# Splitting three weight matrices later, computing the bias products earlier, and sharing the initial semaphore counts five ways

### What does this kernel compute?

```python
x = x + 0.5 * ffn(layernorm(x), ...)      # block 0
x = x + attn(layernorm(x), ...)           # state-space layer
x = x + 0.5 * ffn(layernorm(x), ...)      # block 1

def ffn(x, ...):                          # x: (2, 2048, 256); 2 layers
    for l in range(2):
        h = shift_token(x)
        q, k, v = split(h @ wqkv[l])
        q, k = rotary_xpos(l2norm(q) * qs[l], l2norm(k) * ks[l])
        x = x + local_attention(q, k, v) @ wo[l]      # 8 heads, window 128
        h = shift_token(x)
        h = normalize(h) * ln_g[l] + ln_b[l]
        a, g = split(h @ w1[l] + b1[l])
        x = x + (a * gelu(g)) @ w2[l] + b2[l]
    return x
```

### What does the change do?

VectorE takes part in setting the initial counts: it sets every ninth (17 semaphores), the four other engines two ninths each (34 or 35 in place of 38 or 39). TensorE runs `bias_rows(0)` before it waits for the end of the input norm, as soon as w1 and the constants have been loaded. VectorE's splits of wo, w1 and w2 and `bias_out(0)` move from before `xT_low` to after `kT_out` of the first window, in both blocks (the bias part in block 0 alone). The copy of the constants now comes before `bias_out(0)`, so the bias columns are copied once more behind it.

```diff
         def start_counts(engine, part):
-            for nme in names[part::4]:
+            for nme in names[part::9] + (names[part + 4::9] if part < 4 else []):
                 engine.sem_inc(S[nme], START)
             engine.sem_inc(started, 1)
-            engine.wait_ge(started, 4)
+            engine.wait_ge(started, 5)
...
             def stack(b):            # TensorE
-                if b == 0:
-                    bias_rows(0)
                 pe.wait_ge(S["wqkv_ready"], START + 2 * b + 1)
...
+            if 0 in blocks:
+                pe.wait_ge(S["const_done"], START + 1)
+                bias_rows(0)
             pe.wait_ge(S["const_done"], START + 3)
             for b in blocks:
                 stack(b)
...
         def _(dve):
-            dve.wait_ge(started, 4)
+            start_counts(dve, 8)
...
             def stack(b):            # VectorE
-                if b == 0:
-                    bias_out(0)
                 V_.tensor_copy(small[:], small_raw[:, 0, :]).then_inc(S["small_done"], 1)
                 lo_qkv(2 * b + 1)
-                lo_o(2 * b + 1)
-                lo_1(2 * b + 1)
-                lo_2(2 * b + 1)
                 xT_low(66 * b)
                 sum_squares(65 * b, 1)
                 rope_products(65 * b, 0, 1, "mulk")
...
                 kT_out(65 * b, 0)
+                lo_o(2 * b + 1)
+                lo_1(2 * b + 1)
+                lo_2(2 * b + 1)
+                if b == 0:
+                    bias_out(0)
+                    V_.tensor_copy(small[:, B1A:SMALL], small_raw[:, 0, B1A:SMALL])
                 for j in range(QW):
                     step(b, 0, j, False)
```

### What did one profiled run look like?

One profiled execution on the slowest core, in us unless ns is written; L12 is line 12 of the kernel. 1 busy time (PEld: TensorE's weight loads), 2 busy tenths in 40 slices (PEclk: granted clock), 3 DMA queues, 4 the chain that ended last, 5 costly groups with the idle time before them and its releaser, 6 DMA issues.

```text
span 3493.7 us, 75295 instructions
## 1 busy us (share of the span) xinstructions
PE 3058.5 (88%) x22910; PEld 2610.3 (75%) x22910; DVE 2553.4 (73%) x7737; ACT 2161.8 (62%) x5127; POOL 1903.1 (54%) x1954
## 2 busy tenths in 40 slices
PE   1899999999999998477878776999999889999998
PEld 1688888888888888355555545888888778888887
DVE  3677777777777776588888886777777776777775
ACT  1577878777877776222222225777777777777775
POOL 1466666655566665244444444655665555555655
PEclk9999999999999999788888888999999999999999
DMA  5111111111111111100000003011111110111111
GB/s 178 63 35 37 39 33 33 43 33 33 33 36 33 42 37 42 41 20 20 21 20 20 20 27 126 28 34 35 41 34 37 33 34 30 37 33 37 37 33 43
DMA packets 177056, 138.96 MB, mean 40 GB/s; under 512 B 27411, under 2 KB 173606, under 8 KB 176934
## 3 DMA queue, kind: packets, MB, share of 16 engines
q1 hardware_dynamic: 170544, 136.95, 12.6%
q10 hardware_dynamic: 6390, 0.81, 0.2%
HBM read 83.17 MB, written 46.14 MB: 37 GB/s over the span
## 4 chain that ended last, share of the span: by engine, by line
PE 51%; DVE 19%; issue 12%; ACT 12%; POOL 3%; DMA 2%; SPq 1%; DVEq 0%; ACTq 0%; POOLq 0%; PEldq 0%
PE SC L473 10%; PE TP L473 10%; PE QK L473 9%; ACT probs L937 5%; PE OB L641 4%; PE VB L473 3%; PE OB L473 3%; DVE by_sin L1153 2%; DVE sq_sums L1165 2%; PE SC L609 2%; PE SC L617 2%; PE TP L609 2%; PE TP L617 2%; PE VB L493 2%; PE QK L493 2%
## 5 line engine op out<-in xcount | busy, mean ns | idle before, releaser
L937 ACT ACTIVATE probs<-probs,neg_maxima 128x256 f32<-128x256 f32 x1024 | 506.8, 497 | 88.2 <-DVE neg_maxima L1236 86.9
L1677 POOL TENSOR_TENSOR gg_lo<-gf,gg_hi 128x256 fp32r<-128x256 f32 x320 | 235.4, 736 | 337.2 <-ACT gg_hi L924 337.2
L473 PE MATMUL SC<-hT_hi,w_hi 128*128 128x256 f32 x1024 | 297.5, 291 | 27.9 <-DVE hT_lo L1203 27.9
L473 PE MATMUL SC<-hT_hi,w_lo 128*128 128x256 f32 x1024 | 286.8, 280 | 0.0
L473 PE MATMUL SC<-hT_lo,w_hi 128*128 128x256 f32 x1024 | 286.6, 280 | 0.0
L1211 DVE SCALAR_TENSOR_TENSOR gf<-SC,small,gl 128x256 f32<-128x256 f32 x256 | 117.7, 478 | 230.0 <-ACT gl L917 230.0
L641 PE MATMUL OB<-pT,V 128*64 128x128 f32 x4096 | 253.2, 277 | 25.9 <-ACT pT L944 25.9
L1643 POOL TENSOR_TENSOR inv_norm<-sq_sums_clipped,halfpow 128x8 f32<-128x8 f32 x130 | 213.1, 1640 | 101.7 <-DVE sq_sums_clipped L1168 98.9
L641 PEld LDWEIGHTS OB<-pT,V 128*64 128x64 f32 x4096 | 222.3, 137 | 50.1 <-ACT pT L944 42.1
L917 ACT ACTIVATE gl<-SC,small 128x256 f32<-128x256 f32 x256 | 121.5, 475 | 197.5 <-PE SC L473 196.8
L473 PEld LDWEIGHTS SC<-hT_hi,w_hi 128*128 128x128 f32 x1024 | 193.7, 189 | 41.7 <-issue 34.7
(11 more groups left out here) (271 smaller groups left out, 11190.8 us busy)
## 6 DMA issues: line engine op xcount, KB each, us to landing
u_in<-u_dram SPq DMA_DIRECT2D x136, 128.0 KB, 2.1
u_dram<-x SPq DMA_DIRECT2D x64, 256.0 KB, 2.1
u_shift<-u_dram SPq DMA_DIRECT2D x136, 64.0 KB, 2.3
rope_raw<-in_rope SPq DMA_DIRECT2D x136, 64.0 KB, 2.1
xres<-in_x SPq DMA_DIRECT2D x32, 256.0 KB, 2.7
mid<-xres SPq DMA_DIRECT2D x32, 256.0 KB, 2.2
xres<-mid SPq DMA_DIRECT2D x32, 256.0 KB, 2.7
out<-xres SPq DMA_DIRECT2D x32, 256.0 KB, 2.1
```

Source lines behind the costliest of these rows:

```text
L473: ins = nc.tensor.matmul(out, left[a], right[c], start=(first and n == 0), stop=(last and n == 2))
L937: ins = nc.scalar.activation(probs[:, hp, hh, :], probs[:, hp, hh, :], ACT.Exp, bias=neg_maxima[:, h:h + 1], scale=-1.0, accum_out=rowsum[ ...
L1677: G.tensor_tensor(gg[1][:, c, :], gf[:, c % 2, :], gg[0][:, c, :].bitcast(F32), ALU.subtract).then_inc(S["gg_ready"], 1)
```

### How long did it take before?

| what | value |
|---|---|
| median of 3 executions | 3498.74 us |
| the profiled execution's own time | 3495.53 us |
| its span | 3493.7 us |
| PE, DVE, ACT, POOL busy | 88%, 73%, 62%, 54% |
| mean granted TensorE clock | 0.949 |
| first VectorE instruction, which waits for the initial counts | starts at 6.99 us |
| granted clock of 91 to 97 us, of 2109 to 2117 us, of 2117 to 2127 us | 1.00, 0.50, 0.79 |

### Did it help?

The kernel now needs 1.7% less time.

The changed kernel took 3436.92 us (median; 3435.07 to 3444.80), the kernel before 3498.29 us: a ratio of 0.9828, 95% interval 0.9811 to 0.9845, so 61 us or 1.7% faster. These are medians of four executions of each kernel. The profiled execution's span fell from 3493.7 to 3436.0 us. The prediction was 3494.5 us.

What follows compares the result with a forecast made beforehand. The prediction took two serial prologues, where VectorE's queue sets when TensorE may begin, as what the change acts on. Gains of 5 + 0.8 + 0.4 less 2 made about 4 us, giving 3494.5 us, range 3488 to 3500.

Steps and rivals of the forecast that it cites:

- the long loops are untouched and should pass a shift at their start on to the end: Long loops of both blocks: the change leaves them alone, so time gained in the prologues ahead of them reaches the end.
- The initial counts: Program start: the longest list of counts shrinks from 39 to 35, saving at most 0.7 us, say 0.4.
- Block 0's prologue: Block 0 before its loop: xT_lo comes 10 us earlier, later splits and bias work give back 5, net gain 5 us.
- Block 1's prologue: Block 1 before its loop: xT_lo comes 3.7 us earlier, the moved splits push out 2.9, net gain 0.8 us.
- TensorE's clock: First step of each block: TensorE idles some 7 us during the splits; a renewed slow stretch may cost 1 us or so each.
- The chances: Whole kernel: faster 0.14, within 0.2% 0.81, slower 0.05.
- The way to a loss that was named: First steps: later splits, slow TensorE clock and held-up GpSimd cost more than earlier projections gain, giving 3503 us; slower had chance 0.05.
- Over 0.2% needs nearly the whole 10 us kept: Whole kernel: a gain over 0.2% is 7 us, needing nearly all of the 10 us by which block 0's xT_lo comes earlier.

### Why was the prediction wrong?

**The main cause.** Sharing the initial semaphore counts made VectorE's instruction stream 18 instructions longer, and this moved the long loop of the second block out of a bad place. Before, each of its trips took about 83 us, against 78.7 us for nearly the same loop in the first block: VectorE waited 2.8 and 1.6 us at the loop's turn where no semaphore held it, and five 8 KB packets of instructions went over an instruction queue in each trip. So it is read as waiting for its own instructions. After, both waits and these packets are gone, 14 trips take 61.4 us less, and the median time falls by 61 us. With the counts alone the kernel took 3448.05 us (ratio 0.985). With eight additions to a semaphore that nobody reads, and nothing else, it took 3438.0 us (0.982). With the reordered work alone it took 3495.2 us (0.999). The kernel before took 3496.84 us beside them.

**The step that failed: "the long loops are untouched and should pass a shift at their start on to the end".** Their text is untouched, their place in the instruction stream is not. The prediction asked what each moved instruction costs where it stands, and took the loops' time from the kernel before as given. The runs showed instead that the loop's length depends on where it lies: 83 us a trip in the old place, 78.7 in the new one. The trace before held the hint: nearly the same loop took 78.7 us a trip in block 0 and 83 in block 1, with idle time of VectorE that no semaphore ended. A mark once per trip would have shown that 4.2 us a trip were open there, though not what would free them. Not even then would the direction have been sure: with two instructions added block 1's loop stayed slow (3511.96 us, one execution), and with forty the first block's loop became slow instead, by 2.7 us a trip (3495.25 us, one execution, of which 16 us are an unexplained lengthening of the state-space stretch).

**The initial counts: at most 0.7 us, say 0.4.** The first VectorE instruction came at 6.36 in place of 6.99 us, 0.63 us earlier. Within the forecast as a direct cost, and a hundredth of what this part of the change did.

**Block 0's prologue: 5 us at the first masked scores.** Measured 5.65 us (98.11 against 103.76). The bias products ran from 43.09 us beside the norm, and xT_lo, the low part of the first transposed window, came at 80.44 us where 80.7 was forecast. This step held.

**Block 1's prologue: 0.8 us.** Measured 0.86 us from the first window's load to the first masked scores. It held as well.

**TensorE's clock gives 1 us or so back in each first step.** The direction is seen, and the size was low. In block 0 the granted clock was 0.50 from 92 to 104.4 us after the change, and 1.00 from 103 to 122 us before. From the first of the next window's products to the same point of the next group TensorE took 4.24 us after (from 100.22 us; most of the first six products took 0.63 us each) and 2.29 us before (from 105.86 us; 0.40 us each): 1.95 us at the slow clock. The idle time given as its cause was mis-sized too: TensorE idled 3.71 us before these products and not some 7, and the clock was at 0.50 already at 92 us, ahead of that idle time; TensorE had idled 2.90 us before its products of 89.59 us. (The 1.00 that stands for 91 to 97 us of the kernel before can't be relied on: projection products took 0.63 us each there, as at 0.50, and 0.39 us from 97.3 us on.) Of the 5.65 us, 4.5 are left when the first window of the loop is loaded (118.37 against 122.84 us) and 1.9 one trip later (194.82 against 196.73). In block 1 the mark that begins the ordinary trips comes 0.8 us later after the prologue's first load than before, in spite of the 0.86 gained. How much of these later losses is the clock and how much the later weight loads was not taken apart. As a whole the reordered work brought 1.6 us by the medians where the prediction's terms for it (5 + 0.8 - 2) make 3.8, and its interval (ratio 0.9958 to 1.0019) doesn't tell it from nothing.

**The chances.** The way to a loss that was named, later splits that push the first steps out and 3503 us, isn't seen: the reordered work alone took 3495.2 us against 3496.84. "Over 0.2% needs nearly the whole 10 us kept" counted only the prologues. The sum's terms for the reordered work were off by about 2 us together; the one that was missing was fifteen times as large as the sum.

**How far the mechanism is settled.** Shown: moving the code in VectorE's stream, and nothing else, takes the slow trips off the second block's loop (eight additions) or puts them on the first block's in its place (forty); the slow loops are those with five instruction packets a turn; VectorE's first wait stands at all 14 turns of each slow loop and at none of a fast one, and the second stays at the same instruction number, 1228, when the code moves past it by two. Worked out, and agreeing with the seven kernels, which put the loops at five places: a loop of about 300 instructions is held when it touches three pages of 8 KB and fetched anew when it touches four; five packets would be the four and one ahead. The Trainium skill (Runtime: NRT & Kernel Launch, section Instruction fetch mechanics) says that most engines hold 32 KiB of instructions, that fetching ahead is sequential, and that a taken branch to a page that is not held stalls for a fetch; by its 512 instructions to 32 KiB a page of 8 KB is 128 instructions, an estimate. The stall at the branch is in this trace: 2.9 us from the branch to the next instruction before, 0.3 us after. The section's 16 KiB blocks don't fit VectorE's loop here: the packets that come and go with its waits are of 8 KB (those of another queue, q8, are of 16 KB), and with blocks of 256 instructions there is no alignment at which the block 1 loop of before and the block 0 loop with forty additions both touch more blocks than all the fast ones. Open: with the edge ahead of instruction 1228 the state-space loop of 308 instructions would begin at the last instruction of a page before and touch four, yet no instruction packet is seen in its trips; with the edge one or two instructions earlier than it was read off, every loop of all the kernels agrees. Not tried: other lengths of the loop. The packets and the waits go together in all seven traces; that the waits are for the packets is inferred from this and from their times.

**What stays of the 61 us.** The two profiled spans differ by 57.7 us. Block 0 ends 2.7 us earlier and block 1's 14 stretches are 61.4 us shorter. Against that the state-space stretch between the blocks, whose work the change doesn't touch, took 793.3 after and 789.7 us before, block 1's prologue up to the first mark 0.8 us more, and the end behind the last mark 2.1 us more. In the kernels that differ only in order, counts or additions up to eight the state-space stretch lay between 786.7 and 796.3 us. Differences of a few us between these kernels are therefore not explained here.

### What carries over to other kernels?

When one loop body is built twice, compare its trips by a mark that comes once in each: different times with equal busy work, and idle time that no semaphore ended, point at instruction fetch, and the instruction packets in that stretch support or refute it. Before a small edit's gain or loss is credited to the work that it moved, test the move of the code alone: a few instructions without effect ahead of the loop. A loop of about 300 instructions on VectorE stood near such an edge here, and an edit ahead of it that moved it across was worth 1.7%. A shorter body on that engine may be the robust remedy; it wasn't tried.

### What did the runs show of the hardware that was not expected?

A loop's time depended on where its 300 instructions lay: 78.7 or about 83 us a trip, with 0 or 5 instruction packets of 8 KB. A wait at the closing branch cost 2.8 us and one behind the loop's fifth instruction, read here as the next page's edge, 1.6 us (2.23 us with two additions). With forty additions the first block's loop had the first wait alone, 2.6 us, and took 81.5 us a trip. Eight additions to an unused semaphore ahead of the loops were worth 1.8% of the whole time.
